# Edge features: split and transposed by TensorE and ScalarE, with a staging buffer for each chunk

### Which function is being tuned?

```python
x = x + gcn(layernorm(x))                  # adjacency from one-hots of src, dst; adj @ (x @ W0) + b0
x = x + byte_shift(layernorm(x))           # a small lookup on features 0 to 159
z = layernorm(x)
edge_feat = concat([z[src], z[dst], edge_attr])      # 8192 x (512 + 512 + 64)
h = mish(edge_feat @ W1 + b1)
messages = mish(h @ W2 + b2)
agg = segment_sum(messages, dst)
# then the node update with W3, W4, a layer norm, a top-2 expert network with 64 experts
```

### Which lines change?

The raw edge features go to TensorE directly. It transposes them (`ea_raw_part`); ScalarE copies the result out with rounding, which is the high part (`ea_high`). For the low part TensorE transposes the raw features a second time and adds the high part times a negated identity in the same accumulator (`ea_low_part`); ScalarE copies that out (`ea_low`). GpSimd does none of it. All four chunks are loaded without a wait, in four transfers each. Groups 0 and 1 are handled during the count, 2 to 6 around and behind the convolution, 7 around the first product with W1. On GpSimd the reciprocal root of the degrees moves ahead of W1's first low part, and W1's second low part comes after z. The low part of W2 moves to DVE, behind the first half of the destination product. The first layer norm and its coefficients come one one-hot chunk earlier.

```diff
 # SyncE
-                if c >= 2:
-                    sp.wait_ge(ea_lo_ready, 2 * c - 2)
-                sp.dma_start(ea_raw[:, c % 2], ea_tiles[:, 2 * AT * c:2 * AT * (c + 1), :]).then_inc(ld_ea[c % 2], 16)
+                for g in range(2):
+                    for h in range(2):
+                        sp.dma_start(ea_rows(c)[:, g, :, h, :], ea_tiles[:, 2 * c + g, h]).then_inc(ld_ea[c], 16)
 # GpSimd
+            for half in range(2):
+                pool.affine_select(out=minus_raw[:, half, :], in_=zeros_pp[:, :], compare_op=ALU.not_equal, fill=-1.0,
+                                   base=half * EA, pattern=[[-1, P]], channel_multiplier=1).then_inc(minus_made, 1)
...
-            ea_low(0)
-            ea_low(1)
+            inverse_root(deg[:, :], deg_ready, 1, dinv[:, :], dinv_ready)
+            w1_low(0)
             pool.wait_ge(w_hi_ready, 1)
             pool.tensor_tensor(w1c_lo[:, :], w1c_raw[:, :], w1c_hi[:, :].bitcast(F32), ALU.subtract).then_inc(w_lo_ready, 1)
-            w1_low(0)
-            inverse_root(deg[:, :], deg_ready, 1, dinv[:, :], dinv_ready)
-            ea_low(2)
-            ea_low(3)
+            inverse_root(var_eps[:, 1, :], var_ready, 2, rstd[:, 1, :], rstd_ready)
+            inverse_root(var_eps[:, 2, :], var_ready, 3, rstd[:, 2, :], rstd_ready)
+            pool.wait_ge(z_ready, NC)
             w1_low(1)
-            inverse_root(var_eps[:, 1, :], var_ready, 2, rstd[:, 1, :], rstd_ready)
-            for e in range(4, NT // AT - 1):
-                ea_low(e)
-            inverse_root(var_eps[:, 2, :], var_ready, 3, rstd[:, 2, :], rstd_ready)
-            ea_low(NT // AT - 1)
-            pool.wait_ge(w_hi_ready, 2)
-            pool.tensor_tensor(w2_lo[:, :, :], w2_raw[:, :, :], w2_hi[:, :, :].bitcast(F32), ALU.subtract).then_inc(w_lo_ready, 1)
 # ScalarE
+            def ea_high(g):
+                act.wait_ge(eaT_ps, g + 1)
+                for half in range(2):
+                    act.activation(eaT[0:EA, bass.ts(2 * g + half, 4 * P)], ea_bank(g, 0)[half * EA:half * EA + EA, :],
+                                   ACT.Copy).then_inc(ea_hi_ready, 1)
+
+            def ea_low(g):
+                act.wait_ge(ea_lo_ps, g + 1)
+                for half in range(2):
+                    act.activation(eaT[EA:P, bass.ts(2 * g + half, 4 * P)], ea_bank(g, 1)[half * EA:half * EA + EA, :],
+                                   ACT.Copy).then_inc(eaT_ready, 1)
...
-            ea_out(2)
+            ea_high(2)
+            ea_high(3)
+            ea_low(2)
             ea_high(4)
-            ea_out(3)
-            ea_high(5)
+            ea_low(3)
...              # x2, four activations
-            ea_out(4)
+            ea_high(5)
+            ea_low(4)
             ea_high(6)
-            ea_out(5)
-            ea_high(7)
-            ea_out(6)
+            ea_low(5)
+            ea_low(6)
...              # zT_hi, two activations
+            ea_high(7)
...              # zT, two activations
-            ea_out(7)
+            ea_low(7)
 # TensorE
+            def ea_transposes(g, part, stop):
+                for j in range(4):
+                    last = pe.matmul(ea_bank(g, part)[:, j * P:(j + 1) * P], ea_rows(g // 2)[:, g % 2, j].rearrange("p h a -> p (h a)"),
+                                     ident[:, :], start=j == 0, stop=stop and j == 3, is_transpose=True)
+                return last
...
+            def ea_low_part(g):
...
+                ea_transposes(g, 1, False)
+                for half in range(2):
+                    pe.wait_ge(ea_hi_ready, 2 * g + half + 1)
+                    last = pe.matmul(ea_bank(g, 1), minus_eye[0:EA, half, :], eaT[0:EA, bass.ts(2 * g + half, 4 * P)],
+                                     start=False, stop=half == 1)
+                last.then_inc(ea_lo_ps, 1)
...
             x_times_w0(1, range(DC))
+            ea_raw_part(2)
             pe.wait_ge(adj_ready, 1)
+            ea_raw_part(3)
...              # the convolution
-            for e in range(2, NT // AT - 1):
-                ea_transposes(e)
+            ea_low_part(2)
+            for g in (4, 5, 6):
+                ea_raw_part(g)
+                ea_low_part(g - 1)
+            ea_low_part(6)
...              # transposes of z
-            ea_transposes(NT // AT - 1)
+            ea_raw_part(7)
...              # z times W1, source half, then destination half
+                    if g == 0 and n == 0:
+                        ea_low_part(7)
 # VectorE
             onehots_of(0, 0, True)
-            onehots_of(1, 1, True)
             dve.wait_ge(ld_x, 16)
             layer_norm_moments(xin, 0)
-            onehot_pair(1)
+            onehots_of(1, 1, True)
...              # xd_lo, for c in range(NC)
+                if c == 0:
+                    dve.wait_ge(w_hi_ready, 2)
+                    dve.tensor_tensor(w2_lo[:, :, :], w2_raw[:, :, :], w2_hi[:, :, :].bitcast(F32), ALU.subtract).then_inc(w_lo_ready, 1)
```

More of the change, by code:

```diff
@@ L151, in gnn_ffn_stack @@
         oh_d = nc.alloc_sbuf_tensor_at("oh_d", [P, 2, CT, N], BF16, offset=rows_at + 2 * CT * N * 2)
-        ea_hl = nc.alloc_sbuf_tensor_at("ea_hl", [P, 2, AT, 2, EA], F32R, offset=ohd_at)
+        minus_eye = nc.alloc_sbuf_tensor_at("minus_eye", [P, 2, P], F32R, offset=ohd_at)
+        minus_raw = nc.alloc_sbuf_tensor_at("minus_raw", [P, 2, P], F32, offset=ohd_at + 2 * P * 4)
         xs_hi = nc.alloc_sbuf_tensor_at("xs_hi", [P, NC, D], F32R, offset=over + DC * SE * 4)
@@ L157, in gnn_ffn_stack @@
         w2_raw = nc.alloc_sbuf_tensor_at("w2_raw", [P, DC, D], F32, offset=rows_at + 3 * DC * D * 4)
-        ea_raw = nc.alloc_sbuf_tensor_at("ea_raw", [P, 2, 2 * AT, EA], F32, offset=xs_at)
+        ea_raw = nc.alloc_sbuf_tensor_at("ea_raw", [P, 2, 2, AT // 2, 2, EA], F32, offset=xs_at)
+        ea_third = nc.alloc_sbuf_tensor_at("ea_third", [P, 2, AT // 2, 2, EA], F32, offset=rows_at + 5 * D * 8)
+        ea_fourth = nc.alloc_sbuf_tensor_at("ea_fourth", [P, 2, AT // 2, 2, EA], F32, offset=ohd_at + 4 * P * 4)
         cursor[0] = shared
@@ L237, in l1_banks, with ea_bank, ea_rows @@
             return ((pa, pb), (pg, pa))[s][half] if isinstance(s, int) and s < 2 else l1_ps[half]
+        ea_groups = E // (AT * P)
+        def ea_bank(g, part):
+            return (pg if g in (3, 5) else pb)[:, part, :]
+        def ea_rows(c):
+            return (ea_raw[:, 0], ea_raw[:, 1], ea_third, ea_fourth)[c]
         def l2_banks(s, half):
             return pg if isinstance(s, int) and (s, half) == (0, 1) else pc
-        ld_idx, ld_x, ld_ea, ld_w0, ld_b0, ld_w1, ld_b1, ld_w2, ld_w1c, ld_b2 = map(sem, (
-            "ld_idx", "ld_x", "ld_ea", "ld_w0", "ld_b0", "ld_w1", "ld_b1", "ld_w2", "ld_w1c", "ld_b2"))
-        ld_ea = (ld_ea, sem("ld_ea_odd"))
+        ld_idx, ld_x, ld_w0, ld_b0, ld_w1, ld_b1, ld_w2, ld_w1c, ld_b2 = map(sem, (
+            "ld_idx", "ld_x", "ld_w0", "ld_b0", "ld_w1", "ld_b1", "ld_w2", "ld_w1c", "ld_b2"))
+        ld_ea = tuple(sem(f"ld_ea_{c}") for c in range(4))
         ld_w3, ld_w4, ld_b3, ld_b4, ld_affine, ld_wg, ld_fb2, ld_fw1, ld_fw2 = map(sem, (
@@ L255, in gnn_ffn_stack @@
         pool_link, act_link = map(sem, ("pool_link", "act_link"))
+        minus_made, minus_ready = sem("minus_made"), sem("minus_ready")
         counts_ready, countsT_ps, adj_ready, deg_ready, dinv_ready, var_ready, rstd_ready = map(sem, (
@@ L264, in gnn_ffn_stack @@
             "conv_ps", "z_ready", "zT_ps", "zT_ready", "xw_ps"))
-        ea_hi_ready, ea_lo_ready, eaT_ps, eaT_ready, w_hi_ready, w_lo_ready, xd_ready = map(sem, (
-            "ea_hi_ready", "ea_lo_ready", "eaT_ps", "eaT_ready", "w_hi_ready", "w_lo_ready", "xd_ready"))
+        ea_hi_ready, ea_lo_ps, eaT_ps, eaT_ready, w_hi_ready, w_lo_ready, xd_ready = map(sem, (
+            "ea_hi_ready", "ea_lo_ps", "eaT_ps", "eaT_ready", "w_hi_ready", "w_lo_ready", "xd_ready"))
         idx_rows_ready, xs_stored, xd_stored, ohd_ready, agg_done = map(sem, (
@@ L304, in _ @@
             sp.dma_start(xin[:, :, :], by_node(x)).then_inc(ld_x, 16)
-            ea_tiles = edge_attr.rearrange("(t p) a -> p t a", p=P)
+            ea_tiles = edge_attr.rearrange("(g h j p) a -> p g h j a", p=P, h=2, j=AT // 2)
             def load_ea(c):
-                if c >= 2:
-                    sp.wait_ge(ea_lo_ready, 2 * c - 2)
-                sp.dma_start(ea_raw[:, c % 2], ea_tiles[:, 2 * AT * c:2 * AT * (c + 1), :]).then_inc(ld_ea[c % 2], 16)
+                for g in range(2):
+                    for h in range(2):
+                        sp.dma_start(ea_rows(c)[:, g, :, h, :], ea_tiles[:, 2 * c + g, h]).then_inc(ld_ea[c], 16)
             load_ea(0)
@@ L410, in _ @@
             inverse_root(var_eps[:, 0, :], var_ready, 1, rstd[:, 0, :], rstd_ready)
[L413 to L416, removed]
             def w1_low(g):
@@ L448, in _ @@
             pool.wait_ge(idx_rows_ready, 1)
-            pool.wait_ge(eaT_ready, 2)
+            pool.wait_ge(ea_lo_ps, ea_groups)
```

(57 more changed lines are left out.)

### What does the profiler show before the change?

One profiled execution on the slowest core, in us unless ns is written; L12 is line 12 of the kernel. 1 busy time (PEld: TensorE's weight loads), 2 busy tenths in 40 slices (PEclk: granted clock), 3 DMA queues, 4 the chain that ended last, 5 costly groups with the idle time before them and its releaser, 6 DMA issues.

```text
span 588.0 us, 7080 instructions
## 1 busy us (share of the span) xinstructions
PE 518.7 (88%) x2545; PEld 423.5 (72%) x2545; DVE 453.0 (77%) x695; ACT 373.0 (63%) x392; POOL 189.6 (32%) x155
## 2 busy tenths in 40 slices
PE   4866598798999999999999999999998769999995
PEld 3643476586887787787778778778787547888884
DVE  7977835389779878978978887987986687777575
ACT  1623436389887987987987988898885622533340
POOL 2317527724435634733743653500000010000001
PEclk9878598797999999999999999999998869999998
DMA  8911036513223323322422422401402935665301
GB/s 245 271 25 36 2 120 190 183 48 104 82 83 123 100 78 107 116 79 90 139 66 81 143 71 82 134 0 50 183 1 78 335 90 155 194 214 170 111 32 37
DMA packets 38510, 65.41 MB, mean 111 GB/s; under 512 B 11156, under 2 KB 19608, under 8 KB 38488
## 3 DMA queue, kind: packets, MB, share of 16 engines
q1 hardware_dynamic: 28888, 33.66, 18.3%
q0 software_dynamic: 9600, 31.46, 17.9%
HBM read 63.54 MB, written 1.57 MB: 111 GB/s over the span
## 4 chain that ended last, share of the span: by engine, by line
PE 38%; DVE 24%; ACT 22%; issue 11%; POOL 2%; DMA 2%; DVEq 0%; ACTq 0%; SPq 0%
PE pg L1079 7%; PE pc L903 5%; DVE pre L1338 5%; ACT t L574 4%; ACT t L576 4%; ACT t L572 4%; PE pb L1055 4%; PE pa L1055 4%; ACT h_hi L583 3%; DVE t L1307 3%; DVE m_lo L1329 3%; ACT t L552 2%; PE pg L915 2%; ACT m_hi L590 2%; POOL edge_rows L445 2%
## 5 line engine op out<-in xcount | busy, mean ns | idle before, releaser
L445 POOL DMA_INDIRECT edge_rows<-xs_rows,idx_rows x60 | 78.8, 1313 | 134.2 <-PE pa L884 107.5
L903 PE MATMUL pc<-w_hi,h_hi 128*128 128x512 f32 x232 | 93.4, 403 | 3.0 <-DVE pre L1338 3.0
L903 PE MATMUL pc<-w_lo,h_hi 128*128 128x512 f32 x232 | 91.5, 395 | 0.0
L903 PE MATMUL pc<-w_hi,h_lo 128*128 128x512 f32 x232 | 91.5, 395 | 0.0
L445 POOL DMA_INDIRECT edge_rows<-xd_rows,idx_rows x60 | 75.4, 1256 | 19.4 <-issue 18.0
L464 POOL TENSOR_TENSOR rstd<-var_eps,minus_half 128x1 f32<-128x1 f32 x6 | 4.9, 808 | 202.3 <-DVE var_eps L1487 202.3
L574 ACT ACTIVATE t<-t 128x1024 f32<-128x1024 f32 x62 | 65.4, 1054 | 4.7 <-DVE t L1301 3.8
L576 ACT ACTIVATE t<-t 128x1024 f32<-128x1024 f32 x62 | 65.8, 1061 | 2.0
L552 ACT ACTIVATE t<-pre 128x1024 f32<-128x1024 f32 x30 | 31.8, 1060 | 53.1 <-DVE pre L1338 53.1
L915 PE MATMUL pg<-m_hi,ohd 128*128 128x512 f32 x120 | 48.4, 403 | 13.9 <-DVE m_lo L1329 13.9
L1297 DVE TENSOR_SCALAR t<-t 128x1024 f32<-128x1024 f32 x62 | 43.0, 693 | 20.3 <-ACT t L552 19.6
(11 more groups left out here) (308 smaller groups left out, 1200.2 us busy)
## 6 DMA issues: line engine op xcount, KB each, us to landing
fw_raw<-in_L_ffn_W_dram SPq DMA_DIRECT2D x16, 1024.0 KB, 7.2
w_sb<-in_L_gnn_W_dram SPq DMA_DIRECT2D x2, 2048.0 KB, 10.1
ea_raw<-in_edge_attr_dram SPq DMA_DIRECT2D x4, 512.0 KB, 7.9
fb_rows<-in_L_ffn_b_dram SPq DMA_DIRECT2D x8, 256.0 KB, 6.0
w_sb<-in_L_gnn_weight_dram SPq DMA_DIRECT2D x1, 1024.0 KB, 8.8
w_raw<-in_L_gnn_W_dram SPq DMA_DIRECT2D x1, 1024.0 KB, 8.1
w_sb<-in_L_gnn_W_dram SPq DMA_DIRECT2D x1, 1024.0 KB, 11.3
edge_rows<-xs_rows,idx_rows POOLq DMA_INDIRECT x60, 3.8
```

The source lines that it names most:

```text
L445: pool.indirect_dma_start(edge_rows[:, s % 2, which, t, :], None, (xs_rows, xd_rows)[which][:, :], bass.IndirectOffsetOnAxis(idx_rows[:, w ...
L903: last = pe.matmul(dest[:, j, :], a[:, parity, k, at], b[:, k, :], start=n == 0, stop=n == 3 * DC - 1)
```

### How fast was the old version?

| | |
|---|---|
| profiled execution, its own time / span | 589.99 / 588.0 us |
| PE busy | 518.7 us (88%) |
| DVE busy | 453.0 us (77%) |
| ACT busy | 373.0 us (63%) |
| POOL busy | 189.6 us (32%) |
| chain that ended last: PE, DVE, ACT, issue | 38%, 24%, 22%, 11% |
| mean granted TensorE clock | 0.945 of full speed |

### Faster or slower?

The edit saved 2.4% of the run time.

The changed kernel takes 574.16 us, the median of four runs (573.56 to 576.58), against 590.01 us. The ratio is 0.9759, with a 95% interval of 0.9727 to 0.9791: faster by 15.9 us. The profiled span went from 588.0 to 572.2 us.

The account below looks back on a forecast made before the run. VectorE was taken to hold the prologue's chain, stopped by GpSimd: one-hots 7.3, y 2.1, z 5.4, together 14.8 us, plus TensorE's microsecond or so, less about 1 each for ScalarE and group 7; net about 14, so 576 us, range 571 to 582.

Parts of the forecast that it names:

- net of 14 us: Whole kernel: gains of 14.8 us and TensorE's microsecond or so, against about 1 us each for ScalarE and group 7.
- z gives back 5.4 us: Prologue, VectorE's two z instructions: they took 6.13 us beside GpSimd and should need about 0.7, so 5.4 come back.
- y gives back 2.1: Prologue, VectorE's two small y instructions: they took 2.52 us and should need about 0.4, so 2.1 come back.
- The low part of W1 behind the degrees' root costs nothing: Prologue: VectorE operations with a tensor as second operand, and the statistics, keep pace beside GpSimd, so work moved there costs nothing.
- The one-hots give back 7.3 us: Prologue, VectorE's one-hots: stops of 1.0 twice, 1.05 and 4.2 us go, together 7.3 us, all on the chain.
- TensorE's idling: Behind the one-hots: TensorE no longer idles 4 us and drops its clock, so its backlog shrinks a microsecond or so.
- ScalarE's copies cost about 1 us of waiting: Between convolution and zT: ScalarE has 32 copies where it had 24 instructions, expected to add about 1 us of waiting.
- The worst case of the forecast: ScalarE's copies and alternating banks hold back x2 and zT by as much as VectorE gains; 593 us; slower, chance 0.02.
- Group 7's low part costs about 1 us: First W1 product: the second low part of the edge features, for group 7, puts about 1 us inside it.
- W1's second low part stops one-hots that have slack: First group's source one-hots: GpSimd's second low part of W1 will stop them, but they have slack; no cost counted.

### Why was the prediction right in its time, and which steps missed?

The forecast was 576 us with a range of 571 to 582, for a measured 574.16. The main cause is the one it named: GpSimd's elementwise subtractions stopped VectorE's tensor-scalar instructions on the path into the edge network. With one such subtraction started beside z again, the two z instructions took 5.16 us instead of 1.00 and the kernel 577.74 us; with one put into the one-hots, a single one-hot took 4.61 us and the kernel 580.76. With only the weights' low parts moved out of the way, and the edge features on their old route, the kernel took 576.71 us (ratio 0.9774, interval 0.9714 to 0.9834), and in two of its four runs 573.73 and 573.88, so most of the gain needs no new route for the edge features. What that route gives alone is not shown, beyond the stops of its subtractions that it takes away (y's 1.9 us among them). The Trainium skill, page "SBUF — State Buffer", section "Who interferes with whom", says that VectorE in a two-port mode and GpSimd use one pair of ports, that whichever starts first holds it for its whole instruction, and that the other waits. The trace agrees: with the added subtraction, 4.61 us of one-hot beside 4.62 us of subtraction, which began 0.10 us earlier.

That the forecast came within 2 us is in part luck. Its net of 14 us is close to the 13.5 us that were gained by the first gather of destination rows, but terms that it left out or sized wrong, below, stand on both sides of that sum. And the time hangs on a granted clock that varies between runs of one kernel: in a later run the kernel before took 585.41 us at a mean clock of 0.966, and the profiled run of the changed kernel took 574.06 at 0.967. Run against run at nearly one clock, that is 11.4 us in place of 15.9; which part of the rest belongs to the change is open.

Point by point:

- *z gives back 5.4 us.* It gave 5.1 (6.13 to 1.00). *y gives back 2.1.* It gave 1.9 (2.52 to 0.64). Held.
- *The low part of W1 behind the degrees' root costs nothing.* Held: the update of x beside it takes 1.41 us, as before. The reason was put too widely, as "a tensor as second operand"; what the trace shows beside a subtraction is one operand from PSUM, and the statistics, which read one tensor (1.29 us for two beside a subtraction, 1.28 with GpSimd idle).
- *The one-hots give back 7.3 us, all on the chain, and TensorE about one more.* The counts came 8.1 us earlier, so the sum of 8.3 was met, but the picture behind it was not: in the changed kernel TensorE paces the count, busy for 18.69 us from 11.7 to 30.4 at a granted clock of 1.00, and VectorE waits for it 0.53 us.
- *The step that failed is one left out*: the earlier first layer norm had no term in the sum. With it alone put back, the kernel took 579.04 us, 4.9 more. TensorE then waits for the normalised x and works 10.3 us at a granted clock of 0.64. The new order on TensorE needs that move, and a forecast that counts VectorE's stops alone does not see it.
- *TensorE's idling, about 1 us in the forecast, was priced too low.* One stop of 4.6 us put into the count delayed the counts by 7.5, and taking one of 4.22 out of the kernel before brought them 6.0 forward. TensorE ran at a granted clock of 0.62 for 9.1 us behind the added stop, and in the kernel before at 0.50 from 33.1 to 38.4 us, behind the stop of 4.22.
- *ScalarE's copies cost about 1 us of waiting.* No such wait shows at z: from its end to the first W1 product it is 2.36 us, before 2.53 (54.98 to 57.34, 69.87 to 72.40). ScalarE costs about 0.3 us earlier, where its roundings of W1 and W2 now end late: `y_hi`, the first operand of the convolution, starts at 39.16, while the degrees' root was ready at 38.85 (before, 46.98 and 46.94). The worst case of the forecast, copies that hold x2 and zT back by as much as VectorE gains, did not come; the 593 us it named for it is no sum of its terms, since gains cancelled leave 590.
- *Group 7's low part costs about 1 us inside the first W1 product.* Held: its four transposes and two products stand on the chain with 0.44 and 0.66 us.
- *W1's second low part stops one-hots that have slack.* They were stopped by 1.6 us (3.28 for four, 1.67 before), and the last source product was read only at 64.44, well behind them at 61.1. Held.
- *A cost left out*: W2's low part on VectorE held up one gather, which took 2.45 us where its neighbours take 1.18 and 0.95. The gathers follow each other with 0.30 us between them from 68.06 on, and the rows that the first destination gather reads had landed by 72.6, before it could have come, so this 1.5 us is on the chain.

Behind the first gather of destination rows the kernel before takes 499.7 us (588.0 less 88.28) and the changed one 497.4. These 2.3 us are not in the mechanism. The first 24 products of layer 2 hold 0.6 of them: they took 6.08 us before and 5.46 after, 6.26 with the weights' low parts moved alone, 6.20 with the subtraction beside z, and 5.59 with the subtraction in the one-hots. The product is the same in all; the granted clock was 0.90 there before (112.6 to 118.7 us) and 1.00 after (98.3 to 103.8). Why the full clock comes earlier in some kernels was not tried.

### What carries over to other kernels?

A VectorE instruction that is many times longer than its twins, or a gap called "issue" inside a row of equal instructions, is to be looked up on GpSimd's timeline: if an elementwise instruction ends where the long one does, move it to a place where VectorE works with an operand from PSUM or waits, before anything is rewritten. When such a stop is priced, the consumer counts as well: here TensorE ran dry, worked on at a granted clock of 0.62, and 4.6 us of stop became 7.5 us. Where a change reorders the consumer, list for each input when it is now wanted; here an input left where it came before cost 4.9 us, a third of the gain.

### What did the runs show that was not expected?

A stop shows in the other direction too. In the changed kernel the second gather of source rows starts at 69.54 us, during VectorE's subtraction for W2 (68.89 to 71.17, both inputs in SBUF), and ends 0.8 us after it, at 71.99; its neighbours at 68.06 and 72.30 take 1.18 and 0.95 us. The same length, 2.44 to 2.46 us, shows in the four other kernels with this subtraction on VectorE. In the kernel before, where GpSimd makes W2's low part ahead of the gathers, the second gather takes 0.95 us. A shorter instruction does the same: the gather at 77.31 us starts during a VectorE instruction with both inputs in SBUF (76.82 to 78.05), takes 1.55 us and again ends 0.8 us after it. No run moves W2's subtraction alone.
